# Hybrid block (Mamba, attention over heads, mixture of experts, linear attention) on eight cores: operands of VectorE moved to PSUM, norm scales on GpSimd, a new order of the pieces

**Profile.** One profiled execution on the slowest core, in us unless ns is written; L12 is line 12 of the kernel. 1 busy time (PEld: TensorE's weight loads), 2 busy tenths in 40 slices (PEclk: granted clock), 3 DMA queues, 4 the chain that ended last, 5 costly groups with the idle time before them and its releaser, 6 DMA issues. The chain is left out here.

```text
span 402.6 us, 4035 instructions; the slowest of 8 cores (394.4 to 402.6 us)
## 1 busy us (share of the span) xinstructions
PE 313.2 (78%) x1388; PEld 198.0 (49%) x1388; DVE 296.6 (74%) x405; ACT 174.4 (43%) x391; POOL 225.6 (56%) x102
## 2 busy tenths in 40 slices
PE   4899628688879789746688663989957787998995
...
DVE  5634699999999999999991785734575987884443
ACT  3476786544425438731006223226546006012572
POOL 1400024656474657678991089733341657999575
PEclk9987757878788788885989888889998896999999
...
DMA packets 3284, 4.25 MB, mean 11 GB/s; under 512 B 406, under 2 KB 2591, under 8 KB 3136
## 3 DMA queue, kind: packets, MB, share of 16 engines
...
## 5 line engine op out<-in xcount | busy, mean ns | idle before, releaser
L527 POOL TENSOR_TENSOR weighed<-hs,c_sb 128x1024 f32<-128x1024 f32 x32 | 77.4, 2421 | 87.1 <-ACT c_sb L985 55.2
L1089 PE MATMUL bank<-q_arena,early 128*128 128x128 f32 (+2 forms) x508 | 91.9, 339 | 13.3 <-DVE q_arena L453 5.7
L1089 PEld LDWEIGHTS bank<-q_arena,early 128*128 128x128 f32 x508 | 70.8, 203 | 22.8 <-DVE q_arena L453 6.1
L1089 PE MATMUL bank<-weighed,early 128*128 128x512 f32 x128 | 76.1, 734 | 2.9 <-POOL weighed L527 2.8
L708 DVE TENSOR_TENSOR_SCAN hs<-d_a,bank 128x1024 f32<-128x1024 f32 x32 | 73.1, 2285 | 2.5 <-POOL weighed L527 0.9
L1089 PE MATMUL bank<-late,q_arena 128*128 128x128 f32 (+1 forms) x388 | 54.6, 294 | 9.8 <-ACT q_arena L1077 7.2
L1089 PEld LDWEIGHTS bank<-late,q_arena 128*128 128x128 f32 x388 | 52.3, 209 | 17.5 <-ACT q_arena L1077 7.6
L1089 PE MATMUL bank<-q_bc_parts,pickb 96*128 96x512 bf16 x64 | 26.8, 471 | 35.5 <-DVE bank L699 24.5
L466 POOL TENSOR_TENSOR q_arena<-q_arena 128x2048 f32<-128x2048 f32 x11 | 47.6, 4342 | 9.1 <-ACT q_arena L1047 9.0
L977 ACT ACTIVATE d_a<-q_arena,middle 128x511 f32<-128x511 f32 x64 | 41.5, 710 | 14.3 <-DVE hs L708 12.5
L1089 PEld LDWEIGHTS bank<-weighed,early 128*128 128x128 f32 x128 | 28.8, 232 | 35.0 <-issue 25.2
...
## 6 DMA issues: line engine op xcount, KB each, us to landing
...
```

Of the source, the lines that this page charges most:

```text
L527: pool.tensor_tensor(weighed[:, k % 2, :, :], hs[:, k % 2, :, :], c_sb[:, k % 2, None, :].broadcast_to([P, HALVES, TOK]), ALU.mult) \
L1089: return pe.matmul(out, lhsT, rhs, start=start, stop=stop)
```

**Starting point.**

| | before |
|---|---|
| median, lowest, highest of 3 runs, us | 402.26, 401.38, 406.93 |
| profiled execution, us | 404.61 |
| its span on the slowest core, us | 402.6 |
| spans of the eight cores, us | 394.4 to 402.6 |
| busy: TensorE, VectorE, ScalarE, GpSimd | 78%, 74%, 43%, 56% |
| mean granted TensorE clock, cores 0 to 7 | 0.846 to 0.909 |

**Computes.**

```python
x = L0_attn_a_x                                 # (16, 512, 128) f32
x = x + mamba(layernorm(x))                     # letter m: 256 channels, 16 states, scan over 512 tokens
x = x + ffn(layernorm(x))                       # letter a
x = x + linear_attention_block(layernorm(x))    # letter l
x = x + ffn(layernorm(x))                       # letter c, same weights as a

def ffn(x):                                     # H=16 heads of 8, E=8 experts
    h = rmsnorm(x, gamma1)
    q = (h @ Wq + bq).reshape(b, t, H, 8)
    k, v = split(((h @ Wdown + bdown) @ Wup + bup).reshape(b, t, H, 16))
    att = softmax(einsum('bthd,btgd->bthg', q, k) / sqrt(8))   # between the heads of one token
    out = einsum('bthg,btgd->bthd', att, v).reshape(b, t, D)
    x = x + (out @ Wo + bo)
    h2 = rmsnorm(x, gamma2)
    gate = softmax(h2 @ Wg + bg)
    return x + einsum('btd,edf,bte->btf', h2, We, gate)
```

**Patch.**

- VectorE's `qk` and `pv` products read q and v from their PSUM banks, except for layer a of entry 0. GpSimd's still read the SBUF copies, which ScalarE still makes. The banks of scores and sums are moved to make room.
- GpSimd computes the scales and the shifts of the norms; VectorE's shift step is gone, and its variances are reductions over a column that holds the constant. The factors go into the weights `f_g1` and `f_g2` once.
- The gate's steps are in PSUM up to the last one.
- Experts use three PSUM banks in place of two and four SBUF slots in place of two, and wait for `x1T` in place of the gate.
- The four plans are dealt anew. Over a and c of both entries, GpSimd has 17 products (21 before) and 26 shares (20 before), VectorE 15 products (11) and 13 gated experts (9 before), VectorE's own reductions are 11 of scores and 4 of sums as before, and TensorE has 6 shares (12 before). Layer a of entry 0 begins earlier among the scans of entry 1: its `norm` stands before scan 4 in place of scan 7, and three `pv` products and a `qk` of it are on VectorE between the scans.

```diff
-SLOTS = 2
+SLOTS = 4
...
-m1.scan:13 a0.qk:0 a0.qk:2 a0.score:0 m1.bx:14 a0.shift:0
-m1.scan:14 m1.bx:15 m1.scan:15 a0.score:1 a0.shift:1 a0.score:2 m1.gate a0.shift:2 a0.score:3 a0.shift:3 a0.sum:0
+m1.scan:6 m1.bx:7 m1.scan:7 m1.bx:8 m1.scan:8 m1.bx:9 m1.scan:9 m1.bx:10 a0.qk:1 a0.shift:0 m1.scan:10 a0.pv:0
+m1.bx:11 m1.scan:11 m1.bx:12 m1.scan:12 a0.shift:1 m1.bx:13 a0.score:2 m1.scan:13 a0.pv:1 a0.shift:2 a0.score:3
+m1.bx:14 a0.shift:3 m1.scan:14 m1.bx:15 a0.pv:3 m1.scan:15 a0.sum:3 a0.total a0.o m1.gate a1.norm a0.norm2 a0.logits
...
-                self.ring = (self.low, self.extra)
+                self.ring = (self.low, self.extra, self.extra + 1)
...
+                self.sum_bank = (self.high if b == 0 else self.low, self.low)
+                ring = (self.extra + 1, self.high)
+                self.score_ring = ((self.low,) if b == 0 else ring, ring)
...
-                self.gated = flat(23, 2).rearrange("p (s n) -> p s n", s=SLOTS)
+                self.gated = flat(0, SLOTS).rearrange("p (s n) -> p s n", s=SLOTS)
...
+        def projected(copied, b, p, signal):
+
+            mine = "ac"[p] + str(b)
+            if mine in copied:
+                return seqs[b][signal + "_ready"].sem, sum("ac"[r] + str(b) in copied for r in range(p + 1))
+            return seqs[b][signal + "_projected"].sem, p + 1
...
+        def gate_of(s, n):
+
+            return bank[:, s.high, n * TILES * EXP:(n + 1) * TILES * EXP].rearrange("p (c e) -> p c e", e=EXP)
...
-            def rsqrt(s, norm, n):
+            def rsqrt(s, norm, at):
 
                 pool.wait_ge(s.var_ready.sem, NORM_OF[norm])
-                pool.tensor_tensor(s.rstd[:, 0:n], s.var[:, 0:n], minus_half[:, 0:n], ALU.pow) \
-                    .then_inc(s.rstd_ready.sem, 1)
+                return pool.tensor_tensor(s.rstd[:, at:at + TILES], s.var[:, at:at + TILES], minus_half[:, 0:TILES],
+                                          ALU.pow)
+
+            def scales(s, norm, at=0):
+
+                pool.wait_ge(s.var_ready.sem, NORM_OF[norm])
+                if at == 0:
+                    pool.tensor_scalar(s.minus_mean[:, :], s.mv[:, :, 0], -1.0, None, ALU.mult)
+                link(pool, s.pool_steps, rsqrt(s, norm, at))
+                pool.tensor_tensor(s.shift[:, at:at + TILES], s.minus_mean[:, :], s.rstd[:, at:at + TILES],
+                                   ALU.mult).then_inc(s.rstd_ready.sem, 1)
...
-            def shifts(s, norm, kinds):
-
-                dve.wait_ge(s.rstd_ready.sem, NORM_OF[norm])
-                return dve.scalar_tensor_tensor(
-                    s.shift[:, 0:kinds * TILES].rearrange("p (a c) -> p a c", a=kinds),
-                    s.mv[:, None, :, 0].broadcast_to([P, kinds, TILES]), -1.0,
-                    s.rstd[:, 0:kinds * TILES].rearrange("p (a c) -> p a c", a=kinds), ALU.mult, ALU.mult)
+            def variance(s, at, eps):
+
+                return dve.tensor_reduce(s.var[:, at:at + TILES], s.mv[:, :, 1:2 + eps:eps], AX.X, ALU.add)
...
-                    dve.tensor_scalar(s.var[:, 0:TILES], s.mv[:, :, 1], LN_EPS, None, ALU.add)
-
-                    dve.tensor_scalar(s.var[:, TILES:2 * TILES], s.mv[:, :, 1], 1.0 + RMS_EPS, RMS_EPS * LN_EPS,
-                                      ALU.mult, ALU.add).then_inc(s.var_ready.sem, 1)
+                    variance(s, TILES, 1)
+                    variance(s, 0, 3).then_inc(s.var_ready.sem, 1)
...
-                    multiply_qk(dve, b, s, p, c).then_inc(s["qk_by_vector"].sem, 1)
+                    multiply_qk(dve, b, s, p, c, s.q if (b, p) == (0, 0) else by_tile(low)).then_inc(s["qk_by_vector"].sem, 1)
...
-                    multiply_pv(dve, b, s, p, c).then_inc(s["pv_by_vector"].sem, 1)
+                    multiply_pv(dve, b, s, p, c, s.v if (b, p) == (0, 0) else by_tile(s.v_bank[p])).then_inc(s["pv_by_vector"].sem, 1)
...
-                    dve.tensor_tensor(s.gate[:, :, :], s.gate[:, :, :],
+                    dve.tensor_tensor(s.gate[:, :, :], gate_of(s, 4),
                                       s.g_max[:, :, None].broadcast_to([P, TILES, EXP]), ALU.mult) \
...
-                    if e < 2:
-                        pe.wait_ge(s["gate_shifted"].sem, s["gate_shifted"].at(p))
...
-                    else:
-                        pe.wait_ge(*gated_made(b, p, e - 2))
-                    by_tokens(s.ring[e % 2], s.x1T, f_we[:, e, :]).then_inc(s["expert_ready"].sem, 1)
+                    pe.wait_ge(s["x1T_ready"].sem, s["x1T_ready"].at(p))
...
+                    if e >= len(s.ring):
+                        pe.wait_ge(*gated_made(b, p, e - len(s.ring)))
+                    by_tokens(s.ring[e % len(s.ring)], s.x1T, f_we[:, e, :]).then_inc(s["expert_ready"].sem, 1)
```

More of the change, by code:

```diff
@@ L39 @@
 POOL_PLAN = """
[L40 to L44, removed]
@@ L45 @@
-c1.qk:1 c1.pv:0 c1.qk:2 c1.pv:1 c1.pv:2 c1.pv:3 c0.rstd2 c0.xx1 c0.share:0 c0.share:1 c1.xx1 c1.rstd2 c0.share:2
-c0.share:4 c0.share:5 c1.share:0 c1.share:1 c1.share:2 c1.share:3 c0.share:7 c1.share:5 c1.share:7
+m0.rstd m1.rstd m0.pick m0.w:0 m0.w:1 m0.w:2 m0.w:3 m0.w:4 m0.w:5 m0.w:6 m0.w:7 m0.w:8 m0.w:9 m0.w:10 m0.w:11 m0.w:12
+m0.w:13 m0.w:14 m0.w:15 m1.w:0 m1.w:1 m1.w:2 m1.w:3 a0.rstd a0.rstd_ln m1.w:4 m1.w:5 m1.w:6 m1.w:7 a0.qk:0 m1.w:8
+m1.w:9 m1.w:10 a0.qk:2 m1.w:11 a0.qk:3 m1.w:12 a0.pv:2 m1.w:13 m1.w:14 m1.w:15 a1.rstd a1.rstd_ln a0.rstd2 a0.xx1
@@ new lines @@
+a0.share:0 a1.qk:1 a1.qk:3 a0.share:1 a1.pv:1 a1.pv:2 a0.share:2 a0.share:3 a0.share:4 a0.share:5 a0.share:7 l0.xb
+l0.rstd a1.rstd2 a1.xx1 a1.share:0 a1.share:1 a1.share:2 a1.share:3 a1.share:5 a1.share:7 l1.xb l1.rstd l0.out_rstd
+c0.rstd c0.rstd_ln c0.qk:0 c0.qk:3 c0.pv:0 l1.out_rstd c1.rstd c1.rstd_ln c0.pv:2 c1.qk:1 c1.qk:2 c1.pv:0 c1.pv:1
+c1.pv:2 c0.rstd2 c0.xx1 c0.share:0 c0.share:1 c0.share:2 c0.share:3 c0.share:4 c1.rstd2 c0.share:5 c1.xx1 c0.share:7
+c1.share:0 c1.share:1 c1.share:2 c1.share:3 c1.share:4 c1.share:7
@@ L47 @@
 """
 VECTOR_PLAN = """
[L49 to L53, removed]
@@ L59 @@
[L59 to L63, removed]
@@ L64 @@
-c1.norm2 c1.logits c1.gate c1.gated:1 c1.gated:3 c0.gated:6 c1.gated:4 c1.gated:7 c0.y:0 c0.y:1 c1.y:0 c1.y:1
+m0.norm m0.taps m0.rows:0 m0.rows_low:0 m0.rows:1 m0.weights m1.norm m0.rows_low:1 m0.xc:0 m0.xc:1 m0.z:0 m0.bc m0.s:0
+m0.s:1 m0.dt:0 m0.dt:1 m1.xc:0 m0.bc_low m1.xc:1 m0.z:1 m0.u:0 m0.u:1 m1.z:0 m0.bx:0 m0.scan:0 m1.z:1 m0.bx:1
+m0.scan:1 m0.bx:2 m1.bc m0.scan:2 m1.s:0 m0.bx:3 m0.scan:3 m1.dt:0 m0.bx:4 m0.scan:4 m0.bx:5 m1.s:1 m0.scan:5 m0.bx:6
+m0.scan:6 m1.u:0 m0.bx:7 m0.scan:7 m0.bx:8 m1.dt:1 m0.scan:8 m0.bx:9 m0.scan:9 m0.bx:10 m0.scan:10 m0.bx:11 m0.scan:11
@@ new lines @@
+m0.bx:12 m0.scan:12 m0.bx:13 m0.scan:13 m0.bx:14 m1.bc_low m0.scan:14 m0.bx:15 m0.scan:15 m1.u:1 m1.bx:0 m1.scan:0
+m1.bx:1 m0.gate m1.scan:1 m1.bx:2 m1.scan:2 m1.bx:3 m1.scan:3 a0.norm m1.bx:4 m1.scan:4 m1.bx:5 m1.scan:5 m1.bx:6
+m1.scan:6 m1.bx:7 m1.scan:7 m1.bx:8 m1.scan:8 m1.bx:9 m1.scan:9 m1.bx:10 a0.qk:1 a0.shift:0 m1.scan:10 a0.pv:0
+m1.bx:11 m1.scan:11 m1.bx:12 m1.scan:12 a0.shift:1 m1.bx:13 a0.score:2 m1.scan:13 a0.pv:1 a0.shift:2 a0.score:3
+m1.bx:14 a0.shift:3 m1.scan:14 m1.bx:15 a0.pv:3 m1.scan:15 a0.sum:3 a0.total a0.o m1.gate a1.norm a0.norm2 a0.logits
@@ new lines @@
+a0.gate a1.qk:0 a1.qk:2 a1.score:1 a1.shift:0 a1.shift:1 a1.pv:0 a1.score:2 a1.shift:2 a1.score:3 a1.shift:3 a1.pv:3
+a1.total a1.sum:3 a1.o a0.gated:7 a0.y:0 a0.y:1 l0.norm a1.norm2 a1.logits a1.gate a1.gated:0 a1.gated:1 a1.gated:2
+a1.gated:3 l0.k l0.q l0.k_rstd l0.v a1.y:0 a1.y:1 l0.kv l1.norm l0.out l0.xl c0.norm l1.k l1.k_rstd l1.q l1.v c0.qk:1
+c0.qk:2 c0.score:0 c0.shift:0 l1.kv c0.shift:1 c0.pv:1 l1.out l1.xl c1.norm c0.score:2 c0.score:3 c0.shift:2
+c0.shift:3 c0.total c0.pv:3 c0.sum:3 c1.qk:0 c1.score:0 c0.o c1.shift:0 c1.shift:1 c1.qk:3 c1.score:2 c1.score:3
@@ L65 @@
+c1.shift:2 c1.shift:3 c1.pv:3 c1.sum:3 c1.total c0.norm2 c0.logits c0.gate c0.gated:0 c1.o c0.gated:3 c1.norm2
+c0.gated:5 c0.gated:6 c0.gated:7 c1.logits c1.gate c1.gated:0 c1.gated:2 c0.y:0 c0.y:1 c1.gated:7 c1.y:0 c1.y:1
 """
 SCALAR_PLAN = """
-m0.nrm m0.nT m0.rows_hi:0 m0.rows_mid:0 m0.conv:0 m0.rows_hi:1 m0.conv:1 m1.nrm m1.nT m0.z:0 m0.dt_low m0.bc
-m0.rows_mid:1 m0.bc_mid m0.z:1 m1.conv:0 m0.abs:0 m0.exp:0 m0.abs:1 m0.exp:1 m1.conv:1 m1.z:0 m0.s2:0 m1.z:1 m1.dt_low
-m1.bc m1.abs:0 m1.exp:0 m0.s2:1 m0.rates m0.decay:0 m1.s2:0 m0.decay:1 m1.abs:1 m1.exp:1 m0.cc:0 m0.decay:2 m0.cc:1
@@ L75 @@
[L75 to L79, removed]
@@ L80 @@
-c1.scaled c0.prob:1 c1.nrm c1.hT c0.prob:2 c1.lat c0.prob:3 c1.q c1.k c1.v c1.prob:0 c0.oT c1.prob:1 c0.x1 c1.prob:2
-c1.prob:3 c0.squares c0.x1T c0.gate c0.gated:0 c1.oT c0.gated:1 c1.x1 c1.squares c1.x1T c0.gated:2 c0.gated:3
-c0.gated:4 c1.gate c0.gated:5 c1.gated:0 c1.gated:2 c0.gated:7 c1.gated:5 c1.gated:6
+m0.nrm m0.nT m0.rows_hi:0 m0.rows_mid:0 m0.rows_hi:1 m0.rows_mid:1 m0.conv:0 m0.conv:1 m0.z:0 m1.nrm m0.dt_low m0.bc
```

(75 more changed lines are left out.)

145 lines of the change are left out of this document (71 added, 74 removed).

**Predicted.** VectorE (123.6 of 130 us busy under the scans) and TensorE with GpSimd (56.8 and 51.0 of the last 63 us) were taken as limits, with waiting chains between. Sum: 402 - 7 - 9 = 386 us, range 375 to 397.

**After the run.** The kernel now needs 9.2% less time.

The changed kernel takes 366.74 us (median of 4 runs, 364.44 to 368.08), against 403.31 us for the kernel before, run on the same chip: a ratio of 0.908, 95% interval 0.900 to 0.916. It is 36.6 us faster; the forecast was 386 us with 375 to 397.

The account below looks back on a forecast made before the run.

Parts of the forecast that it names:

- Collisions exist, and operands in PSUM end them: VectorE products, gate and variance steps: with operands in SBUF they wait for GpSimd, up to 6.58 us against 2.28.
- The 7 us for the removed collisions: VectorE's products, gate and variances: four worst cases give back 14.6 us, perhaps half on the path, 7 us.
- the four worst instructions of the trace before: VectorE's slowest product, gate and variance cases: 2.2 + 4.3 + 4.3 + 3.8 = 14.6 us of waiting for GpSimd.
- The 9 us for the new deal: Attention and expert stages: redealt work, three expert banks with four slots, attention started earlier under the scans, together 9 us.
- the first term: The 7 us expected from VectorE instructions no longer waiting for GpSimd.
- The slower side, about 411 us: Scans and norms: 9 us added to VectorE, scales queued behind GpSimd's 4 us products; slower by over 2% 0.05.

**Why the prediction was wrong: right mechanism, two terms added that only pay together.**

**The outcome's main cause.** The new plans (which engine makes which piece, and in what order) and the removed collisions work only together. With everything changed but the plans the kernel took 406.3 us (402 to 405 before), with the new plans and everything but the operand forms 397.0 us, with both 366.7 us. Of the gap between the last two, 26.5 us hang on one thing: whether VectorE's products of attention (q times k, probability times v) read q and v from PSUM or from SBUF (393.3 us with that alone put back).

**Collisions exist, and operands in PSUM end them: right.** It was forecast that VectorE instructions of the old form wait for GpSimd. In the changed kernel the 2048-element product on VectorE takes 2.28 to 2.29 us at each of its 11 uses that read PSUM; the four left with both operands in SBUF take up to 4.30 us. The 32-element gate product, once 4.52 us, is 0.19 us each time, the variance 0.15 to 0.17 us. With the products put back to SBUF, a VectorE product and a GpSimd product issued together took 6.60 us and over, in turns. The Trainium skill, page "SBUF — State Buffer", section "SBUF: two separate sides", states an exclusive lock on a port pair that the two engines share, held for the whole instruction and taken by a VectorE operation with two SBUF inputs; the trace agrees, with 13.10 us for two GpSimd products that took 8.98 beside VectorE products with one operand in PSUM.

**The 7 us for the removed collisions: mis-sized, in both directions.** The forecast took 14.6 us of VectorE's collisions from the four worst instructions of the trace before and put half on the path. Under the old plans 22.6 us of VectorE time, nearly all of it collisions, went away and the kernel gained nothing (406.3 us; 405.3 with the one new wait, 7.8 us on TensorE, moved aside). VectorE had been busy there 50 of 73 us in what was left of layer a and 68 of 104 in layer c, and what it was freed of became idle time. Under the new plans the same collisions are far larger than the old trace shows: with q and v in SBUF the products cost VectorE 24.5 us more (8.5 under the old plans) and GpSimd's products 13.3 us more (7.2), and the kernel takes 26.5 us more. GpSimd's side of it was in the rows and in no term. The forecast says that the VectorE product of 6.58 us ran inside a GpSimd product of 6.60 us; in fact it began at 313.4 us, when VectorE's product before it had ended, waited until the GpSimd product ended at 317.8, and then took its own 2.2 us, while that GpSimd product had itself lost 2.1 us (4.48 at best) to VectorE's first.

**The 9 us for the new deal: the step that failed.** The forecast gave the new deal, three expert banks and the earlier start of attention 9 us together, with no sum behind the figure, and added them to the first term as if each kept its worth without the other. With the new operations in both kernels, new plans for old gave 39.5 us (406.3 to 366.7), four times the forecast, though both of these have the third bank. By stretch the two traces show where: the scans begin 10.8 us earlier (42.0 for 52.8) and end at nearly the same time (189.2 for 188.4), having taken in 12.3 us more of VectorE's work and 23.7 us more of TensorE's; the rest of layer a takes 50.4 us for 72.0, the linear stretch 30.7 for 35.1, layer c 94.5 for 109.0. With the old plans in layer c alone the kernel took 378.3 us, so layer c is 11.5 us of it. The forecast named the earlier start of layer a in half a sentence, and did not look at the opening: VectorE was idle for 24.3 us ahead of the first scan. The new opening is 11.4 us shorter, with 6.6 us less of this idle time and 4.8 us of VectorE's work moved behind the first scan.

**The slower side, about 411 us, did not come.** It was feared that added VectorE work would lengthen the scans, 123.6 of 130 us full, and that norms would wait behind GpSimd's 4 us products. VectorE was as full as before (123.9 of 130 us), since the room came from the earlier start. GpSimd's scales of layer a of entry 1 began 0.1 us after the variance was there, the engine having been idle; the longest that VectorE waited for a power behind them was 3.4 us.

**The third bank.** It was lumped into the 9 us; alone it is worth 6.6 us (373.4 us with two), and its largest trace is one wait of 8.1 us.

What stays open: the scales on GpSimd in place of VectorE, the four slots and the wait for `x1T` were never put back alone. The gate in PSUM together with the variances as reductions has only the difference between 397.0 and 393.3 us to its name, from runs of two batches whose intervals overlap. Within the plans, the earlier opening, the moved shares (TensorE 6 for 12) and the order were not told apart ahead of layer c. That the old plans leave no gain because VectorE is not what the stages behind the scans wait for is read from its idle time there; no run shows which wait took its place.
